# Block's result kept in memory by chunks of 4096 contiguous bytes per partition

### What does this kernel compute?

```python
def block(x):                                   # layer 0
    residual = x
    h = relu(einsum('bchw,oc->bohw', x, pw1_w) + pw1_b)
    ...                                         # masks, offsets, three depthwise convolutions of 128 channels
    out = einsum('bchw,oc->bohw', fused, sel_pw) + pw_b
    return out + residual

def mix(x):                                     # layer 1, x is the block's result
    x_proj = einsum('bchw,mc->bmhw', x, w_in)   # 16 maps
    f = fftshift(fft2(x_proj)); ...             # histogram, two peaks, gain
    x_enh = ifft2(ifftshift(f * gain)).real
    return x + einsum('bmhw,cm->bchw', x_enh, w_out)
```

### What does the change do?

The internal tensor `block_out` is laid out by chunks: in one chunk, each partition's two halves lie side by side, so that one run in memory is 2 x 512 x 4 = 4096 bytes. The four slots of the mix are views of the same two `xr` buffers in which each slot is one run of 4096 bytes per partition; the loads of `x` in phase A keep the old views `xa`, in which a pair of slots is interleaved by halves. Arithmetic, order of issue and waits are not touched.

```diff
-        xr = [xr2[s // 2][:, :, (s % 2) * CHUNK:(s % 2 + 1) * CHUNK] for s in range(XSLOTS)]
+        xa = [xr2[s // 2][:, :, (s % 2) * CHUNK:(s % 2 + 1) * CHUNK] for s in range(XSLOTS)]
+        xr_flat = [xr2[s // 2].rearrange("p h x -> p (h x)")[:, (s % 2) * KH * CHUNK:(s % 2 + 1) * KH * CHUNK] for s in range(XSLOTS)]
+        xr = [v.rearrange("p (h x) -> p h x", h=KH) for v in xr_flat]
...
-        y_dram = nc.dram_tensor("block_out", [KH, P, PIX], F32, kind="Internal").ap()
+        y_dram = nc.dram_tensor("block_out", [NCH, P, KH * CHUNK], F32, kind="Internal").ap()
...
-                sp.dma_start(xr[s], src).then_inc(x_in[s], 16)
+                sp.dma_start(xr[s] if phase else xa[s], src).then_inc(x_in[s], 16)
...
-                sp.dma_start(xr[s], y_dram[:, :, bass.ds((j * 4 + s) * CHUNK, CHUNK)].rearrange("h p x -> p h x"))\
+                sp.dma_start(xr_flat[s], y_dram[bass.ds(j * 4 + s, 1)].rearrange("c p x -> (c p) x"))\
...
-                    sp.dma_start(y_dram[:, :, bass.ds((j * 4 + s) * CHUNK, CHUNK)].rearrange("h p x -> p h x"),
-                                 yst[s % 2]).then_inc(y_out[s % 2], 16)
+                    sp.dma_start(y_dram[bass.ds(j * 4 + s, 1)].rearrange("c p x -> (c p) x"),
+                                 yst2[:, s % 2 * KH * CHUNK:(s % 2 + 1) * KH * CHUNK]).then_inc(y_out[s % 2], 16)
```

### Where does the old version spend its time?

How to read it: one execution, slowest core, us unless ns; L and a number is a source line. 1 busy time by engine, 2 the same in 40 slices (tenths; PEclk the granted TensorE clock), 3 DMA queues, 4 the chain that set the end, 5 groups by cost and what they waited for, 6 DMA issues and landing times.

```text
span 4514.5 us, 105038 instructions
## 1 busy us (share of the span) xinstructions
PE 3797.3 (84%) x31008; PEld 2497.5 (55%) x31008; DVE 3282.4 (73%) x5949; ACT 2786.7 (62%) x4521; POOL 1535.9 (34%) x1416
## 2 busy tenths in 40 slices
PE   8789979899797997979979789798897888887962
PEld 5674557545575455744567445673466735566440
DVE  6786679666796767966779567895669955797653
ACT  6677657575575755756657566576656666665730
POOL 1337213371143702436024450335403262133710
PEclk9899999899899998989989999899998999999975
DMA  5369639995499955999459984699747997389939
GB/s 173 117 194 384 239 106 314 326 392 187 126 335 334 371 172 151 333 339 352 155 175 335 346 326 143 209 342 355 288 141 232 343 364 259 121 279 331 383 140 304
DMA packets 736261, 1186.40 MB, mean 263 GB/s; under 512 B 120574, under 2 KB 386223, under 8 KB 735952
## 3 DMA queue, kind: packets, MB, share of 16 engines
q1 hardware_dynamic: 686800, 1144.60, 73.4%
q0 software_dynamic: 49152, 37.87, 3.8%
HBM read 666.27 MB, written 478.15 MB: 253 GB/s over the span
## 4 chain that ended last, share of the span: by engine, by line
issue 27%; PE 26%; DVE 18%; POOL 14%; DMA 5%; SPq 5%; ACT 3%; DVEq 1%; POOLq 0%; ACTq 0%
POOL work L543 13%; PE ps L1331 5%; PE ps L1243 5%; DVE work L930 5%; PE ps L1227 3%; DVE work L935 2%; SPq L392 2%; DVE work L781 2%; DMA work<-conv_out 2%; PE ps L1232 2%; PE ps L1250 2%; PE ps L1386 1%; DVE xr L954 1%; ACT side L605 1%; DMA out<-xr 1%
## 5 line engine op out<-in xcount | busy, mean ns | idle before, releaser
L1331 PE MATMUL ps<-work,arena 128*128 128x384 f16 x3072 | 1047.1, 341 | 119.3 <-DVE work L935 57.3
L508 POOL DMA_DIRECT2D ends<-arena x384 | 209.5, 547 | 2016.5 <-DVE arena L790 1185.0
L1386 PE MATMUL ps<-work,pwh 128*128 128x512 f16 x3072 | 736.4, 384 | 185.1 <-issue 124.4
L1331 PE MATMUL ps<-work,side 128*128 128x224 f16 x3072 | 807.5, 263 | 2.1 <-ACT side L605 0.7
L1331 PE MATMUL ps<-work,ends 128*128 128x192 f16 x3072 | 765.7, 249 | 0.0
L986 DVE SCALAR_TENSOR_TENSOR yst<-ps,xr 128x512 f32<-128x512 f32 x512 | 329.9, 686 | 551.7 <-PE ps L1386 290.4
L930 DVE TENSOR_TENSOR work<-work,k_mask 128x2304 f16<-128x2304 f16 x512 | 691.7, 1351 | 5.1 <-PE ps L1331 1.4
L1386 PEld LDWEIGHTS ps<-work,pwh 128*128 128x128 f16 x3072 | 284.4, 98 | 609.8 <-issue 308.5
L543 POOL TENSOR_TENSOR work<-arena,work 128x1536 f16<-128x1536 f32 x128 | 425.7, 3327 | 551.9 <-ACT work L654 551.8
L1331 PEld LDWEIGHTS ps<-work,arena 128*128 (+1 forms) x3072 | 442.4, 144 | 255.4 <-issue 228.8
L543 POOL TENSOR_TENSOR work<-work 128x1536 f16<-128x1536 f32 x128 | 432.3, 3377 | 170.9 <-ACT work L654 170.9
(11 more groups left out here) (202 smaller groups left out, 6682.5 us busy)
## 6 DMA issues: line engine op xcount, KB each, us to landing
xr<-in_x SPq DMA_DIRECT2D x512, 512.0 KB, 7.5
block_out<-yst SPq DMA_DIRECT2D x256, 512.0 KB, 6.8
xr<-block_out SPq DMA_DIRECT2D x256, 512.0 KB, 6.0
out<-xr SPq DMA_DIRECT2D x256, 512.0 KB, 5.0
conv_out<-work SPq DMA_DIRECT2D x512, 192.0 KB, 4.7
conv_out<-yst SPq DMA_DIRECT2D x512, 192.0 KB, 4.6
work<-conv_out SPq DMA_DIRECT2D x64, 1536.0 KB, 9.8
arena<-conv_out SPq DMA_DIRECT2D x56, 1536.0 KB, 9.6
```

Of the source, the lines that this page charges most:

```text
L1331: return T.matmul(out, lhs, rhs, start=start, stop=stop, skip_group_check=True)
L1386: mm = T.matmul(ps[2 * g + h][:, :], w[:, q, h * P:(h + 1) * P], parts[d][:, 2 - q if g else q], start=(i == 0 and q == 0), stop=(i == 2 a ...
```

### What were the times without the change?

| what | before |
|---|---|
| median of 3 runs (lowest to highest) | 4520.72 us (4514.58 to 4525.01) |
| the profiled execution, its own time | 4516.34 us |
| its span in the profile | 4514.5 us |
| busy: PE, DVE, ACT, POOL | 3797.3, 3282.4, 2786.7, 1535.9 us |
| DMA: packets, megabytes, mean rate | 736261, 1186.40 MB, 263 GB/s |
| stores `block_out<-yst`, loads `xr<-block_out` | 256 each, 512 KB each |
| their median time from issue to landing | 6.8 us and 6.0 us |

### What was expected?

DMA engines were taken to bound phase D, DVE mainly phase C; 20 us from eight phases D, 2 to 3 from the last mix and perhaps 4 from phase C's mixes sum to about 27 us: 4494 us, 8 in 10 between 4446 and 4522.

### Did it help?

The edit hardly moved the run time (-0.21%).

The changed kernel takes 4507.17 us (median of 15 runs, 4500.21 to 4515.19) against 4515.91 us for the kernel before (15 runs, 4510.88 to 4525.54). The ratio is 0.9979, with a 95% interval of 0.9970 to 0.9987: faster by 0.2%, 8.7 us, and surely not by 27 us.

The account below looks back on a forecast made before the run.

Parts of the forecast that it names:

- 27 us: Whole kernel: summed gain of phases D, the last image's mix and the mixes inside phase C, about 27 us.
- the start of the prediction: Phase D paced by DMA engines, phase C with the mix mainly by DVE; half of block_out's packets go, no bytes.
- the price: Each packet removed saves 10 ns over 16 engines: 2.6 us per image, 20 us in eight phases D.
- The line through two mean durations: Through 74.7 ns for 1720 bytes (phase D) and 61.4 ns for 1366 (phase C without mix): 10 ns plus 0.038 per byte.
- the prediction's own rows: Profile rows for 120 us of phase D: DMA engines busy at 1.04 of capacity at 384 GB/s, PE 114 us.
- the way to the slower side: Phase D: packets overlap, so bytes alone may set the rate; with stores delaying loads, 4533 us; chance of slower 0.10.
- The harm that it feared in addition: Phase D: larger contiguous stores hold up conv_out loads queued behind them; 1% on phase D would add 12 us.
- The terms for the mix: Last image's mix, paced by transfers, gains 2 to 3 us; seven mixes inside phase C perhaps 4 us.
- The term for phase C, 4 us: The seven mixes inside phase C gain perhaps 4 us of their 18 us, as phase C belongs mainly to DVE.

Follow-up runs that it names:

- the engines relieved: Changed kernel with half of GpSimd's phase D subtractions and the 1x1 convolution's low-weight pass left out, all transfers kept: 4497.09 us, ratio 0.9945.

### Why was the prediction too large?

The main cause of the outcome: phase D, in which the block's result is made and stored, is paced by the bytes that the DMA engines move, about 3.67 MB per pair of chunks (two of an image's 32) at 390 to 396 GB/s, and the extra time of a packet is mostly hidden behind the packet next to it. The change halves packets and moves the same bytes. What shows it: with half of GpSimd's subtractions and a third of the matmuls of the 1x1 convolution left out, a pair of chunks still took 9.32 us; with half of the stored bytes left out in addition, at the same number of packets, it took 8.12 us in seven pairs at full clock (12.9% less for 14% fewer bytes; 8.11 us in five pairs of another image, but 8.69 us in a third); and in a stretch of 110 us of phase D, before and after, 16 or more packets were in flight 98% of the time. Against that, `block_out` in runs of 1024 bytes, 8192 packets more per image than before at the same bytes, lengthened phase D by 0.95 us only. What holds the rate near 395 GB/s, the engines, their paths or the memory, no run here tells.

Point by point:

- That the DMA engines bound phase D, that VectorE bounds phase C with the mix, and that no byte goes away, was the start of the prediction. For phase D the runs bear it out. That phase C is VectorE's was argued from busy times and not tested.
- That 4096 packets go per image from the stores and as many from the loads is right: the queue has 65536 packets fewer in eight images.
- The step that failed is the price: a packet was taken to cost "about 10 ns" beyond its bytes, which was spread over 16 engines and put into the time in full, 2.6 us per image and 20 us in eight phases D. By the packets' median durations 10 ns looks right (2 x 84 - 159 = 9 ns), and the durations summed over the whole kernel fell by 30 us per engine. That this is close to the 27 us of the forecast is chance, as only 9.4 us of it lie in the phases D, 1.2 us per image or 4.6 ns per packet. As time the price was wrong: a typical phase D lost 0.45 us, 1.8 ns per packet, and adding packets cost 1.9 ns each. The line through two mean durations measured how long a packet stays in flight, not how long it keeps the next one out.
- The warning stood in the prediction's own rows. A DMA share of 1.04 means that durations overlap, so they can't be added up to time. The prediction named this ("the bytes alone may set the rate") as the way to the slower side and gave "within 0.2%" a chance of 0.24, against 0.66 for faster; by the runs it is near to what happened in phase D, without a loss. The harm that it feared in addition, larger stores holding up the loads behind them, didn't come: the loads of conv_out land in 9.6 to 9.7 us after, 9.6 to 9.8 before.
- The terms for the mix: the last one, taken as paced by transfers, took 0.7 us less in the profile (103.05 and 102.38 us), where 2 to 3 us were expected; a kernel with packets of 2048 bytes, laid out by chunks, took 99.7 us there, so 0.7 us is within what varies. Fewer than 16 packets were in flight about 30% of the time in the last mix, so the transfers don't fill it. The term for phase C, 4 us, is not resolved.
- Where the 8.7 us come from is open in the main. Phases D account for 3.6 us at most, by their medians, and for nothing by their sum in the profiled executions; for the rest the profiles show no single place.

The Trainium skill, in "DMA: Bandwidth & Descriptors", section "Two DMAs through the same engine are not ordered", says that descriptors in one queue of one DMA engine start in order but are pipelined. The trace agrees: packets' durations fill 1.04 to 1.06 of the engines' time in phase D. The Trainium skill, in section "Why small descriptors are slow (HBM only)" of the same page, gives a fixed cost of about 3 cycles per packet beside one cycle per 32 bytes. As an estimate from that, with the 850 MHz that the Trainium skill gives there for the fabric taken as the clock of these cycles, 4096 packets fewer over 16 engines are 768 cycles or 0.9 us per image. The traces have 0.45 us, half of that, and far from 2.6 us.

### What carries over to other kernels?

Where the DMA share of a stretch is near or over 1, take the gain of larger packets from a run with more or fewer packets at the same bytes, not from the packets' durations; here, between runs of 1, 2 and 4 KB, those durations overlapped, and what remained of a packet's cost was under 2 ns. Only fewer bytes made this phase faster by more than 2% (129.3 to 137.1 us in six of the seven images with half of the stored bytes, against 141.2 us at best with the engines relieved). A cycle that closes almost without a gap through load, cast and subtraction is no proof that the cycle is the limit: the loads of `conv_out` landed in 9.6 to 9.7 us in the changed kernel, in 10.4 to 11.0 us with the engines relieved and in 8.5 to 8.8 us with fewer bytes stored: the landing that closes the loop grew and shrank with what else was queued. It takes a run with one link shortened to tell.

### What did the hardware show unexpectedly?

Relieving TensorE could make the phase slower. With half of GpSimd's subtractions left out, the granted clock in phase D of the changed kernel stayed at 0.99 or more, and a typical phase D took 143.35 us. With a third of the 1x1 convolution's matmuls left out as well, the clock in stretches of phase D fell to between 0.83 and 0.96, which is a mix of the full level of 2.4 GHz and the lower one of 1.2 GHz. In images 1 to 3, at 0.83 to 0.85, phase D took 151.7 to 153.1 us, longer than the 144.1 us of the kernel before, which does all of the matmuls, while images 4 and 5, at 0.94 to 0.96, took 141.2 us.

TensorE was waiting when the clock fell. In image 2 it was idle from 1465.06 to 1469.39 us, for a cast that was waiting for a load, and the clock fell at 1468.37 us. The timeline shows both waits, and the window the 6.82 us at half clock that followed:

```profile
1467.78 1.47 ACT L656 CAST work<-arena 128x1536 f16<-128x1536 f32 x1 [3.89 <-DMA arena<-conv_out]
...
1469.39 2.74 PE L1388 MATMUL ps<-work,pwh 128*128 128x512 f16 x6 [4.33 <-ACT work L656]
```

```profile
1454.71:1468.37 13.66, 9.52 (x85) 4.49 (x83) 7.98 (x12) 7.78 (x9) 3.31 (x2) 1.00 1.02 357
1468.37:1475.19 6.82, 5.80 (x29) 2.37 (x30) 2.62 (x4) 6.60 (x8) 3.29 (x2) 0.50 1.05 400
```
